# Second batch's first norm and keys moved into VectorE's first wait, key-stack copies spread round the norms, and some turns one step later, in a two-block transformer kernel

**Profile.** The page is one execution under the profiler, slowest core; times in us unless marked ns, Lnnn a source line. Parts: engine busy times, 40 slices in busy tenths (PEclk is TensorE's granted clock), DMA queues, the critical chain, the costliest instruction groups (busy, mean ns, idle before and its releaser), DMA issues.

```text
span 192.6 us, 2359 instructions
## 1 busy us (share of the span) xinstructions
PE 166.2 (86%) x689; PEld 97.6 (51%) x689; DVE 122.6 (64%) x405; ACT 108.4 (56%) x194; POOL 62.9 (33%) x88
## 2 busy tenths in 40 slices
PE   2989993779565798999998879799999989999993
PEld 1633552334131565566565534336767657667781
DVE  3378798845356369967686591855876957448451
ACT  3364639656654326979857454667356264654631
POOL 2249462414342031645520020143343244342310
PEclk9996998599966558999999987999999999999999
DMA  5497800000000000000000000000000000001001
GB/s 170 144 302 213 238 12 0 2 0 2 2 0 0 0 2 0 0 3 0 0 0 3 0 0 0 2 0 3 2 0 0 3 0 0 0 0 54 0 3 54
DMA packets 4562, 5.85 MB, mean 30 GB/s; under 512 B 413, under 2 KB 3270, under 8 KB 4550
## 3 DMA queue, kind: packets, MB, share of 16 engines
q1 hardware_dynamic: 4134, 5.29, 9.0%
q10 hardware_dynamic: 416, 0.42, 0.7%
HBM read 5.17 MB, written 0.52 MB: 30 GB/s over the span
## 4 chain that ended last, share of the span: by engine, by line
PE 69%; DVE 14%; ACT 9%; issue 3%; POOL 1%; DMA 1%; SPq 0%; DVEq 0%; ACTq 0%; POOLq 0%
PE bank L1047 7%; PE bank L1193 4%; PE bank L1081 4%; PE bank L1100 4%; PE bank L1195 3%; PE bank L1194 3%; PE bank L1176 3%; PE bank L1178 3%; PE bank L1177 3%; PE bank L1103 3%; PE bank L940 3%; PE bank L864 3%; PE bank L1162 2%; PE bank L999 2%; DVE stats L1248 2%
## 5 line engine op out<-in xcount | busy, mean ns | idle before, releaser
L1522 DVE SCALAR_TENSOR_TENSOR pair<-bank,pair 128x512 fp32r<-128x512 f32 x32 | 21.6, 690 | 19.0 <-ACT pair L818 18.9
L1434 DVE TENSOR_REDUCE nmax<-bank 128x2 f32<-128x308 f32 x64 | 26.8, 471 | 10.2 <-PE bank L1047 9.9
L597 POOL TENSOR_TENSOR pair<-early,pair 128x512 fp32r<-128x512 f32 x16 | 20.5, 1287 | 39.1 <-ACT pair L811 39.1
L786 ACT ACTIVATE prob<-bank 128x512 f32<-128x512 f32 x40 | 22.7, 596 | 10.1 <-PE bank L1081 10.0
L1047 PE MATMUL bank<-pair,q_s 97*128 97x308 f32 x64 | 21.2, 403 | 3.2 <-DVE nmax L1434 2.2
L818 ACT ACTIVATE pair<-bank 128x512 fp32r<-128x512 f32 x32 | 18.8, 596 | 6.1 <-PE bank L1178 4.8
L811 ACT ACTIVATE pair<-early 128x512 fp32r<-128x512 f32 x16 | 10.1, 632 | 21.0 <-DVE early L1518 21.0
L510 POOL TENSOR_TENSOR rstd<-vare,m_half 128x4 f32<-128x4 f32 x10 | 10.2, 1020 | 35.7 <-DVE vare L1253 30.1
L1047 PEld LDWEIGHTS bank<-pair,q_s 97*128 97x128 f32 x64 | 12.8, 211 | 13.9 <-DVE nmax L1434 7.7
L1081 PE MATMUL bank<-q_s,pair 112*128 112x512 f32 x40 | 17.6, 449 | 0.7 <-ACT q_s L623 0.7
L521 POOL TENSOR_TENSOR w_l<-w_s,w_h 128x512 fp32r<-128x512 f32 x8 | 10.1, 1279 | 20.6 <-DVE nm_part L1445 20.6
(11 more groups left out here) (224 smaller groups left out, 320.6 us busy)
## 6 DMA issues: line engine op xcount, KB each, us to landing
w_s<-in_w SPq DMA_DIRECT2D x1, 1024.0 KB, 7.7
prob<-in_w SPq DMA_DIRECT2D x1, 1024.0 KB, 12.7
x_t<-in_x SPq DMA_DIRECT2D x2, 256.0 KB, 2.7
wf_s<-in_w_ffn SPq DMA_DIRECT2D x1, 512.0 KB, 4.4
row<-in_rows SPq DMA_DIRECT2D x1, 260.0 KB, 3.3
wc_s<-in_w_ctx ACTq DMA_DIRECT2D x1, 256.0 KB, 4.1
out_x<-x SPq DMA_DIRECT2D x1, 256.0 KB, 2.0
out_x<-x SPq DMA_DIRECT2D x2, 128.0 KB, 1.8
```

What stands on the lines that cost most here:

```text
L597: pool.tensor_tensor(ec_l[:, n % NEC], ec[:, n % NEC], ec_h[:, n % NEC].bitcast(F32), ALU.subtract).then_inc(ec_lo, 1)
L786: nc.scalar.activation(prob[:, u % NPR], bank[ST[u % 3]][:], ACT.Exp).then_inc(prob_ready, 1)
L1434: dve.tensor_reduce(nmax[:, b, q, j, g:g + 2], item_bank("score", n)[:, 0:2 * TK].rearrange("p (h k) -> p h k", k=TK), AX.X, ALU.max, nega ...
L1522: dve.scalar_tensor_tensor(out=hid_l[:, g % NH], in0=bank[RING[g % 4]][:], scalar=0.0, in1=hid_h[:, g % NH].bitcast(F32), op0=ALU.max, op1 ...
```

**Old kernel.**

| what | value |
|---|---|
| median of 3 runs | 194.19 us (193.58 to 195.37) |
| the profiled execution's own time | 194.7 us |
| its span in the trace | 192.6 us |
| TensorE busy | 166.2 us (86%) |
| VectorE busy | 122.6 us (64%) |
| ScalarE busy | 108.4 us (56%) |
| GpSimd busy | 62.9 us (33%) |
| mean granted clock of TensorE | 0.92 |

**Computes.**

```python
x = x + L0_xattn(layernorm(x), ctx)   # elu(..)+1 of Q and K; Q @ (K^T V) / (Q * sum K + eps); @ Wo; norm, gamma, beta
x = x + L0_ffn(layernorm(x))          # a gated cell, two steps (one per batch), then tanh(x @ wo + c @ uo + bo)
x = x + L1_xattn(layernorm(x), ctx)   # softmax attention, 16 heads of 8, padding masked
x = x + L1_ffn(layernorm(x))          # 8 experts, the best 2 of each token, 128 -> 256 -> 128
```

**Modification.** It leaves the arithmetic as it is and moves instructions. The parts are:

- SyncE issues the load of `x` (1), and all that stand behind it, when `x` (0) has landed, and no longer when `wc_s` has.
- TensorE's opening: the bias product of batch 1 stands behind the turn of batch 0, the queries (0) before the keys (1), and the turn (1) between the two states.
- VectorE takes the statistics of batch 1 before the keys (0), norms all four tiles of it, and takes keys and values (1) out of the bank (`second_keys_values`), where it takes the smaller of the key and zero, so that the exponential (1) now has scale 1. ScalarE does two tiles and two copies less and copies both states out.
- ScalarE's `keys_of(1)`, `(2)` and `(3)` each stand one place later: behind the norm (0), the norm (1) and the second three `tanh`.
- `weight_hi(4)` and `(5)` go to units 6 and 8.
- At the third norm VectorE does three tiles of four and ScalarE one.
- `HASTE` is 3, the first turn of batch 1 is at unit 17 of the tail, and two pieces (`UNIT_LATE`) stand behind `pv`.

```diff
-           10: (1, T_NORM0), 13: (0, T_IN), 14: (0, T_GATE), 16: (1, T_NORM1), 18: (0, T_COMB), 21: (1, T_NORM2)}
+           10: (1, T_NORM0), 13: (0, T_IN), 14: (0, T_GATE), 17: (1, T_NORM1), 18: (0, T_COMB), 21: (1, T_NORM2)}
...
+UNIT_LATE = (13, 18)
...
-        HASTE = 4
+        HASTE = 3
...
-            sp.wait_ge(ld_wc, 16)
+            sp.wait_ge(ld_x[0], 16)
             load_x(1)
...
             normalise(LN_X, 0, lambda b, j: x_t[:, b, j], a_n, a_ready_act)
-            keys_values(0)
+            keys_values()
+            key_exp(0)
             copy_out(bank[6][:], a_f[:, 0], a_tr, 1, a_f_ready)
-            key_exp(0)
-            keys_values(1)
+            query_exp(0)
             key_exp(1)
-            query_exp(0)
-            normalise(LN_X, 1, lambda b, j: x_t[:, b, j], a_n, a_ready_act)
+            state_out(0)
             denominator(0)
+            state_out(1)
             copy_out(bank[7][:], a_f[:, 1], a_tr, 2, a_f_ready)
...
             keys_of(0)
-            keys_of(1)
             normalise(LN_X1, 0, lambda b, j: x1[:, b, j], z_n, z_ready_act)
             copy_out(bank[6][:], z_f[:, 0], z_tr, 1, z_f_ready)
-            keys_of(2)
+            keys_of(1)
...
-                    keys_of(3)
-            for k in range(2):
-                weight_hi(k)
+                    keys_of(2)
+            keys_of(3)
...
-                for k in (2, 3) if b == 0 else (4, 5):
+                for k in (2 * b, 2 * b + 1):
                     weight_hi(k)
...
-                normalise(LN_X2, b, lambda b, j: x2[:, b, j], s_n, s_ready_act)
+                normalise(LN_X2, b, lambda b, j: x2[:, b, j], s_n, s_ready_act, NJ - 1)
...
-                if u in (10, 12):
-                    weight_hi(6 + (u - 10) // 2)
+                if u in (6, 8, 10, 12):
+                    weight_hi(4 + (u - 6) // 2)
...
-                if u - UPB in UNIT_PE:
+                if u - UPB in UNIT_PE and u - UPB not in UNIT_LATE:
                     tail(*UNIT_PE[u - UPB])
...
                 if u >= LAG:
                     pv(u - LAG)
+                if u - UPB in UNIT_LATE:
+                    tail(*UNIT_PE[u - UPB])
...
+            def second_keys_values():
+                dve.wait_ge(kv_mm, 2)
+                dve.tensor_scalar(k0_m[:, KV_OF[1]], halves(1)[:, :, 0], 0.0, None, ALU.min).then_inc(k0_neg, 1)
+                dve.tensor_copy(v0[:, KV_OF[1], 0:P], halves(1)[:, :, 1]).then_inc(v0_ready, 1)
...
             ln_apply(LN_X, 0, x_t, a_n, NJ_DVE).then_inc(a_ready, 1)
-            keys_phi(0)
             dve.wait_ge(ld_x[1], 16)
             ln_stats(LN_X, 1, x_t[:, 1])
+            keys_phi(0)
+            constants()
+            ln_apply(LN_X, 1, x_t, a_n).then_inc(a_ready, 1)
+            second_keys_values()
+            queries_phi(0)
             keys_phi(1)
-            state(0)
-            constants()
-            ln_apply(LN_X, 1, x_t, a_n, NJ_DVE).then_inc(a_ready, 1)
-            queries_phi(0)
-            state(1)
             reciprocal(0)
```

More of the change, by code:

```diff
@@ L968, in _ @@
             key_value_bias(0)
-            key_value_bias(1)
             pe.wait_ge(ld_ctx, 16)
@@ L974, in _ @@
             turn_a(0)
+            key_value_bias(1)
+            queries(0)
             keys_values(1)
-            queries(0)
             state(0)
+            turn_a(1)
             state(1)
-            turn_a(1)
             numerator(0)
```

27 lines of the change are left out of this document (14 added, 13 removed).

**Predicted.** A chain through all engines bounds it before 62 us, mostly TensorE's products to 129, TensorE alone after. Terms 1.2 + 1.5 + 0.15 - 0.4 + 0.7 + 0.3 = 3.45 us, from the median 194.19 to 190.7; range 188.5 to 193.2.

**Outcome.** Faster: a run takes 2.9% less time than it did.

| | before | changed |
|---|---|---|
| median | 193.89 us (193.58 to 195.37, 4 runs) | 189.43 us (187.38 to 189.84, 4 runs) |
| the profiled execution's own time | 194.7 us | 187.38 us |
| its span | 192.6 us | 185.5 us |

The ratio of changed to before is 0.971, with an interval of 0.962 to 0.980. A second comparison of the same two kernels, with 6 and 17 runs, gave 0.976 (0.971 to 0.981). The ratios leave out executions over 1.5% above the fastest of their kernel. Against 194.19 us these are 188.5 and 189.5 us. The forecast was 190.7, so the change gave 4.7 to 5.7 us, where 3.5 were expected.

A forecast was written before the change was run, and what follows sets the result against it.

The forecast's parts named there:

- The opening: 5 to 25 us: TensorE's list sooner and its clock staying up give 1.2 us, between no gain and 2.0.
- the 14.1 to 14.6: Sign in the opening: TensorE's numerator (0) starts at 14.1 to 14.6 us, against 15.12 before.
- the opening gives nothing: Rival: the clock stays down until 15 us or later, so the opening's 1.2 is lost; 191.9 us, chance 18%.
- The key stacks: 28 to 50 us, ScalarE: the second stack moved later lets the norm (0) start at 31.7, 1.5 us sooner.
- The cover: ScalarE near 49 to 52 us: the fourth stack fits ahead of a wait for TensorE and costs nothing; without it, 0.5.
- The third norm: 57 to 62 us: VectorE's third tile costs 0.3, ScalarE's dropped tile saves 0.44; net 0.15 us sooner.
- The wait for the projection at 112 us: Attention: claimed to stay, since VectorE's work there is the same; no gain was counted.
- the one at 106.42: Attention: TensorE's wait of 0.82 for VectorE's split maxima goes, 0.7 us sooner (0 to 0.8).
- The seams: Attention, 74 to 115 us: a score ahead of the maxima's turn costs 0.15 in each of three groups, 0.4 later.
- the late turns: 115 to 129 us: of TensorE's waits of 0.41 at 121.53 and 0.65 at 124.47, 0.3 us is won.
- the clock gives back more: Rival: a low-clock stretch 3 us shorter, with shorter pauses near 35 and 116 us, gives 1.4 more; 189.3 us, chance 17%.
- The rivals that did not come: Maxima too late: all six groups wait 0.35, 193.1 us, 13%. Slower: the clock also falls in the attention, 196.3, 7%.

The follow-up runs named there:

- haste4: The changed kernel with four items ahead again (`HASTE` 4), late pieces kept; ratio to the kernel before 0.978 (0.972 to 0.984).
- open_only: The kernel before with the opening's part of the change alone (loads and engine orders); 192.74 us, ratio 0.994 (0.990 to 0.997).
- late_undone: The changed kernel with the two late pieces back ahead of `pv`, `T_NORM1` still at unit 17; ratio to the kernel before 0.977 (0.966 to 0.988).
- after_again: The changed kernel measured once more, unedited, beside the kernels with products of ones; 189.08 us, ratio to the kernel before 0.976 (0.971 to 0.981).
- haste4b: The changed kernel with `HASTE` 4 again, the same kernel as haste4 in a second measurement; ratio to the kernel before 0.970 (0.964 to 0.976).
- before_norm1: The kernel before with the turn `T_NORM1` at unit 17 instead of 16, alone; ratio 1.000 (0.997 to 1.004).
- before_fill13: The kernel before with two products without use in TensorE's pause at 13.5 us; ratio 0.995 (0.991 to 0.999).
- before_warm: The kernel before with five products of ones ahead of TensorE's first product; ratio 1.001 (0.998 to 1.005).
- stacks_only: The kernel before with only the moves of key stacks and weight roundings; ratio 0.985 (0.980 to 0.990), 2.9 us.
- norm1_16: The changed kernel with `T_NORM1` back at unit 16, late pieces still behind `pv`; ratio to the kernel before 0.980 (0.972 to 0.987).
- after_warm: The changed kernel with five products of ones ahead of TensorE's first product; 189.34 us, ratio to the kernel before 0.970 (0.964 to 0.975).
- fill_both: The changed kernel with products without use at the third part's gates and first scores and between 26 and 31 us; 185.58 us, ratio to before 0.959.

**Why the prediction was right and wrong.**

**The opening: 1.2 forecast, 1.2 measured**, the number right and half the mechanism. "What is last instead is TensorE's own list" holds down to the queries (0) only; then it is ScalarE and VectorE up to the keys (1), to which the sum gave "up to 0.5". The numerator (0) came at 13.95 and at 14.96 in two profiles of one kernel, on either side of the 14.1 to 14.6. In nine of the twelve profiles with the new opening it came at 14.96 or later, so there the list brought none of its 0.5 to 1.0. What did come is the other half, the clock: no fall at 15 us in any of them (in haste4 TensorE was slow there from the start). The residual came at 22.51 and 23.52, before the 23.6. That 1.2 was hit so closely is in part luck: the sum took the speed of the first list as fixed, and it differs from run to run. The rival "the opening gives nothing" had its condition right in most profiles (TensorE slow until about 14 us) and its result wrong.

**The key stacks: 1.5 forecast, 1.74** against before, 1.61 against open_only. The cover held: nothing waits for the fourth stack, and the norm (1) did not wait for GpSimd. In the changed profile the norm (0) starts at 29.20, 0.03 behind GpSimd's numbers (29.17), so the next stack that is moved would bring nothing.

**The third norm: 0.15 forecast.** Its two tiles of before were 0.65, three are 0.91, so the third costs 0.26, between the row's 0.33 and the 0.19 that the prediction worked out from the Trainium skill, VectorE: DVE Perf Modes, section on the TRN2 errata. ScalarE's one tile took 0.49, where two took 0.88: 0.39 less. Net 0.13.

**The attention: this is the step that failed.** The prediction had "The wait for the projection at 112 us stays, since VectorE's work there is the same". Its premise holds: VectorE's work there is the same, and stands 2.4 us behind `pv` in both kernels. The conclusion fails, because TensorE comes to the wait later: 1.37 became 0.49. It is a wait for VectorE's maxima, behind the projection, the same kind as the one at 106.42 that the prediction did see go, and both shrink with `HASTE` 3: late_undone and after_again have 0.27 and 0.49 in their place, haste4b and before_norm1 have both. The seams were sized right: 0.4 forecast for three groups, 0.45 measured. But of the 0.6 won in that group 0.5 is lost again at the next wait, for batch 0's last norm (0.37 before, 0.92 now in late_undone), unless its turn at unit 13 stands behind `pv`. To that piece the prediction gave nothing: its term for the late turns had only the waits at 121.53 and 124.47, 0.3 forecast, 1.19 measured, of which 0.75 is the piece at unit 13 (to the router) and 0.44 the rest. The wait at 121.53 was not a late piece's at all, but `T_NORM1`'s. In all 1.55 for a forecast of -0.4 + 0.7 + 0.3 = 0.6: some 0.9 of the 1.2 to 2.2 us that the forecast lacked. These are readings of traces; the whole times of the kernels in between lie too close to tell the parts from each other.

**The clock.** The prediction named a sign of being wrong that came: the places of low clock became fewer, two for four. The rest is the rival "the clock gives back more" in part, as an estimate. Executions of the kernel before have mean granted clocks of 0.92 to 0.938, those of the changed one 0.935 to 0.946: one to two short stretches fewer (a stretch of 3.4 us at half is 0.009 of the span). At 0.2 us for each low microsecond that is 0.7 to 1.4. The rival named the two places, 35 and 116 us; it was the one at 116 that went, and the one at 15. The rule that it cited has a clock that activity releases, on a watch that runs freely against the program: the Trainium skill, TensorE: Matmul & The Clock Gate, part 1. The traces agree as to the scatter: haste4 and haste4b are one kernel, and one has the fall at 114 us and the other has not. They do not agree at the start, where TensorE works without a gap from 3.5 to 3.9 us on and comes to speed only at some moment between 9 and 14 us, in haste4 at 23.5; here the measurement decides. What remains open is which of the change's moves makes a fall behind 110 us rarer. Of the eight profiles with `HASTE` 4, before, open_only, before_fill13, before_warm and haste4 have it ahead of the router, and stacks_only, before_norm1 and haste4b have not. Of the ten with `HASTE` 3 none has it there, but norm1_16, after_warm and fill_both have one between router and experts.

**The rivals that did not come**: no group lost more than 0.2 at its seam, and nothing was slower.

**What to carry to other kernels.**

List every wait over 0.3 us of a stage before the terms are written, and for each both what ends it and what the waiting engine does until it asks: a change of order moves the second even where the first stays. Then go on to the next wait, since what is won at one can be lost there. Here a piece of side work that waits for another engine stood better behind the main product of its step than ahead: two such moves gave 1.19 us in the trace. And where an engine's clock falls in a pause of the chain, compare kernels by many runs and by step distances at equal clock, and try products without use in the pause: here they gave 4.05 us, nearly as much as the whole reordering.

**What the runs showed of the hardware that was not expected.**

- TensorE starts slow and comes to full speed at some moment between about 9 and 14 us, and in haste4's profile at 23.5 us, all that time without a gap in its work. Products from 1.64 us on did not bring it sooner. The granted-clock row reads 1.00 all that time; the durations show it (2.08 and 1.10 for the same 512 columns).
- The same pause of 1.37 us was followed by a fall of the clock in the kernel before (0.76 from 112 to 119 us) and not in stacks_only (1.00 from 105 to 115); and of two executions of one kernel haste4 had the fall and haste4b had not.
- A fall of some 3.4 us costs 1.53 us between router and experts (after_warm, fill_both) and 1.53 at 114 us in haste4, but only 0.98 at 114 us in the kernel before. There a wait of 0.37 for VectorE's norm, which stacks_only has at full clock, is covered by the slower products; that this is the whole difference is not shown.
